# Token sums in bf16 one step later, and the last batch's inverse root ahead of its gathers: one core, two attention and expert layers

**Profiler page.** One profiled execution on the slowest core, in us unless ns is written; L12 is line 12 of the kernel. 1 busy time (PEld: TensorE's weight loads), 2 busy tenths in 40 slices (PEclk: granted clock), 3 DMA queues, 4 the chain that ended last, 5 costly groups with the idle time before them and its releaser, 6 DMA issues.

```text
span 578.6 us, 15144 instructions
## 1 busy us (share of the span) xinstructions
PE 430.3 (74%) x6377; PEld 311.4 (54%) x6382; DVE 390.6 (68%) x932; ACT 210.7 (36%) x247; POOL 138.1 (24%) x161
## 2 busy tenths in 40 slices
PE   3548857887878857876859766779998788978717
PEld 1425756665656523533435344647687665865514
DVE  6774886689666778988884878467466744453536
ACT  2313422676456623451152332014711353117312
POOL 4202123523210020312422120204222432101570
PEclk9956789989797857575685867559988988889957
DMA  8872057736671052031531410533434353140112
GB/s 244 234 193 102 9 142 216 223 105 178 202 172 52 10 133 59 24 106 29 150 94 36 104 35 5 172 79 102 163 105 116 115 190 102 55 108 17 33 43 73
DMA packets 46935, 62.61 MB, mean 108 GB/s; under 512 B 9266, under 2 KB 38578, under 8 KB 46610
## 3 DMA queue, kind: packets, MB, share of 16 engines
q1 hardware_dynamic: 38612, 33.25, 21.2%
q0 software_dynamic: 8256, 28.40, 16.9%
HBM read 39.15 MB, written 6.55 MB: 79 GB/s over the span
## 4 chain that ended last, share of the span: by engine, by line
PE 50%; DVE 29%; issue 8%; ACT 8%; POOL 3%; DMA 1%; SPq 0%; DVEq 0%; ACTq 0%
PE ps_turn L398 9%; PE ps_turn L386 5%; DVE tsum L1223 4%; DVE gm L1220 3%; PE ps_score L774 3%; POOL moe L1530 3%; PE ps_proj L820 3%; PE ps_score L748 2%; PE ps_turn L553 2%; PE ps_score L809 2%; PE ps_proj L791 2%; PE ps_proj L678 2%; ACT pT L958 2%; DVE turned L1273 2%; PE ps_proj L710 2%
## 5 line engine op out<-in xcount | busy, mean ns | idle before, releaser
L958 ACT ACTIVATE pT<-ps_score 128x1024 f32<-128x1024 f32 x64 | 65.3, 1024 | 148.1 <-PE ps_score L774 86.1
L398 PE MATMUL ps_turn<-wblock,xn 128*128 128x128 f32 x368 | 58.2, 324 | 9.8 <-ACT xn L412 9.1
L355 POOL DMA_INDIRECT xg<-rows,token_of x46 | 45.5, 989 | 72.0 <-DVE token_of L1156 52.0
L398 PEld LDWEIGHTS ps_turn<-wblock,xn 128*128 128x128 f32 x368 | 55.2, 237 | 11.8 <-ACT xn L412 10.8
L949 ACT ACTIVATE pT<-ps_score 128x1024 f32<-128x1024 f32 x32 | 32.7, 1023 | 73.0 <-PE ps_score L622 72.4
L363 POOL DMA_DIRECT2D wblock<-in_L_we x38 | 21.9, 577 | 148.0 <-issue 148.0
L1220 DVE TENSOR_REDUCE gm<-ps_score 128x8 f32<-128x1024 f32 x32 | 39.0, 1219 | 18.7 <-ACT pT L949 17.4
L386 PE MATMUL ps_turn<-xgT,wblock 128*128 128x128 f32 x368 | 48.1, 285 | 3.2 <-issue 3.2
L1324 DVE TENSOR_REDUCE gm<-ps_score 128x16 f32<-128x1024 f32 x32 | 38.9, 1216 | 15.6 <-PE ps_score L748 15.5
L386 PEld LDWEIGHTS ps_turn<-xgT,wblock 128*128 128x128 f32 x368 | 45.2, 199 | 5.6 <-issue 5.3
L1530 POOL DMA_INDIRECT moe<-sorted_y,pos x32 | 30.7, 960 | 53.7 <-DMA sorted_y<-ys 29.9
(11 more groups left out here) (279 smaller groups left out, 886.2 us busy)
## 6 DMA issues: line engine op xcount, KB each, us to landing
wblock<-in_L_we POOLq DMA_DIRECT2D x38, 578.0 KB
wblock<-in_L_we SPq DMA_DIRECT2D x8, 578.0 KB, 5.5
qT<-xs SPq DMA_DIRECT2D x24, 128.0 KB, 2.7
q2raw<-xn SPq DMA_DIRECT2D x24, 128.0 KB
sorted_y<-ys SPq DMA_DIRECT2D x22, 128.0 KB, 1.8
eq<-xs SPq DMA_DIRECT2D x18, 128.0 KB, 2.4
ek<-xl SPq DMA_DIRECT2D x18, 128.0 KB, 2.4
rows<-xn SPq DMA_DIRECT2D x8, 256.0 KB
```

The lines of the kernel that those rows point to most:

```text
L355: po.indirect_dma_start(out=xg[:, 2 * (g % 2) + n, :], out_offset=None, in_=rows[g // NG], in_offset=bass.IndirectOffsetOnAxis(ap=token_of ...
L398: ins = te.matmul(EX[:, n * P:(n + 1) * P], hT[:, n, c * P:(c + 1) * P], w2[:, 2 * (g % 2) + n, c * D:(c + 1) * D], start=(c == 0), stop=( ...
L958: nc.scalar.activation(pT[:, n % 2, :], SLOT[PLACE["p2", L, b, u]], ACT.Exp).then_inc(s.p, 1)
```

**Starting point.**

| what | value |
|---|---|
| time, median of 3 runs | 579.8 us (579.33 to 583.25) |
| the profiled execution: time | 580.29 us |
| its span on the core | 578.6 us |
| PE, DVE, ACT, POOL busy | 430.3, 390.6, 210.7, 138.1 us |
| mean granted clock of PE | 0.788 of full speed |

**Task.**

```python
xn = _layernorm(x)
s = _L0_attn_ref(xn, ...)      # windowed causal attention, 16 heads
g = _silu(_L0_ffn_ref(xn, ...))
x = x + s * g
xn = _layernorm(x)
s = _L1_attn_ref(xn, ...)      # windowed attention, then layer norm and an MLP with exact GELU
g = _silu(_L1_ffn_ref(xn, ...))
x = x + s * g
# in _L1_ffn_ref: every token goes through one of 8 experts
top_idx = jnp.argmax(gate_logits, axis=-1)
h = jax.nn.relu(x @ w1[e] + b1[e]); y = h @ w2[e] + b2[e]
# in _L1_attn_ref, after the attention: residual2 = out
h = gelu(layernorm(out) @ w1 + b1); return h @ w2 + b2 + residual2
```

**Change tried.** Five edits. (1) `lane_hot` and `tile_hot` become bf16. A token's number does not fit bf16, so it is split into the row within its block (`row`, 0 to 127) and 128 times the block's number (`step128`), which stand side by side in `tile_hot`: one product now gives 46 columns instead of 23, and `keep_tokens` copies them out of PSUM and adds the halves. (2) In `one_hots` one small operation goes (the subtraction of 1 is folded into the constants `lane` and `past`) and one of 128x368 comes (the second half). (3) `sum_tokens` and `keep_tokens` move by one step, to at(1, 1) and ROUTE_AT + 4; in at(1, 1) `keep_tokens` stands ahead of `reduce0`. `first_rows(1)` moves by one step too. (4) The four batches' last gathers move: batches 0 to 2 one to two steps earlier and with lower counts to wait for (28, 29, 30 weighings instead of 29, 30, 31), batch 3 to at(10, 3), behind `mlp_root(3)` of at(10, 2); `mlp_bias(3)` goes behind it. (5) The tanh of batch 3 goes from at(10, 3) to at(10, 7), behind the last GELU.

```diff
-LAST_GATHER = {at(9, 9): 5, at(9, 10): 6, at(10, 0): 7, at(10, 1): 8}
+LAST_GATHER = {at(9, 8): 0, at(9, 9): 1, at(9, 10): 2, at(10, 3): 3}
...
-        lane_hot = moe[:, :].rearrange("p (t k) -> p t k", t=NTT)
-        tile_hot = left[:, 0:NTT * NXT].rearrange("p (t j) -> p t j", j=NXT)
-        lane, tile_of = pickB, best
+        lane_hot = moe[:, 0:NTT * D // 2].bitcast(BF16).rearrange("p (t k) -> p t k", t=NTT)
+        tile_hot = left[:, 0:NTT * NXT].bitcast(BF16).rearrange("p (z t j) -> p z t j", z=2, j=NXT)
+        lane, tile_of, pos_tiles = pickB, best, pickA
+        tile_sums = flat(pick8)[:, 0:2 * NXT]
...
-                    ins = te.matmul(ED[:, 0:NXT], lane_hot[:, t, :], tile_hot[:, t, :], start=(t == 0), stop=(t == NTT - 1))
+                    ins = te.matmul(ED[:, 0:2 * NXT], lane_hot[:, t, :], tile_hot[:, :, t, :], start=(t == 0), stop=(t == NTT - 1))
...
-                    if s == at(1, 0):
+                    if s == at(1, 1):
                         sum_tokens(0)
-                    if s == ROUTE_AT + 3:
+                    if s == ROUTE_AT + 4:
                         sum_tokens(1)
...
                         join_tanh(1, 2)
+                    if s == at(10, 7):
                         join_tanh(1, 3)
...
-                st(nc.vector.tensor_reduce(tile_of[:, :], tile_hot, AX.X, ALU.add))
-                st(nc.vector.tensor_scalar(tile_of[:, :], tile_of[:, :], -1.0, None, ALU.add))
-                st(nc.vector.tensor_tensor(lane[:, :], lane[:, :], tile_of[:, :], ALU.subtract))
-                st(nc.vector.tensor_tensor(tile_hot, tile_no[:, None, :].broadcast_to([P, NTT, NXT]),
+                st(nc.vector.tensor_reduce(tile_of[:, :], hot, AX.X, ALU.add))
+                st(nc.vector.scalar_tensor_tensor(out=lane[:, :], in0=tile_of[:, :], scalar=-float(P), in1=posf[:, :],
+                                                  op0=ALU.mult, op1=ALU.add))
+                st(nc.vector.tensor_tensor(hot, W["past"][:, None, :].broadcast_to([P, NTT, NXT]),
                                            tile_of[:, :, None].broadcast_to([P, NTT, NXT]), ALU.is_equal))
-                st(nc.vector.tensor_tensor(tile_hot, tile_hot, W["token"][:, :, None].broadcast_to([P, NTT, NXT]), ALU.mult))
+                st(nc.vector.tensor_scalar(tile_hot[:, 1, :, :], hot, W["row"], None, ALU.mult))
+                st(nc.vector.tensor_tensor(hot, hot, step128[:, :, None].broadcast_to([P, NTT, NXT]), ALU.mult))
...
-                nc.vector.tensor_copy(token_of[:, :], ED[:, 0:NXT]).then_inc(r_tok, 1)
+                st(nc.vector.tensor_copy(tile_sums, ED[:, 0:2 * NXT]))
+                nc.vector.tensor_tensor(token_of[:, :], tile_sums[:, 0:NXT], tile_sums[:, NXT:2 * NXT], ALU.add).then_inc(r_tok, 1)
...
                         mlp_root(c)
-                        mlp_bias(c)
+                        if c < B - 1:
+                            mlp_bias(c)
...
                     if s in LAST_GATHER:
-                        po.wait_ge(g1.pv, NU * (B - 1) + LAST_GATHER[s])
-                        gather(1, LAST_GATHER[s] - 5)
+                        po.wait_ge(g1.pv, NU * (B - 1) + min(NU, 4 + LAST_GATHER[s]))
+                        gather(1, LAST_GATHER[s])
+                    if s == at(10, 3):
+                        mlp_bias(B - 1)
```

More of the change, by code:

```diff
@@ L33 @@
     "first": (("ident", P), ("L0_wqk", 2 * P), ("sel", 64), ("L0_gw", NE), ("L0_bqk", 2), ("L0_rms", 2)),
-    "second": (("iota8", NTT * NE), ("cnst", 2 * P + NTT + NXT + NE + NE * NE), ("lane", P), ("token", NTT), ("L0_gb", NE), ("L0_wv", 32), ("L0_bv", 32),
+    "second": (("iota8", NTT * NE), ("cnst", 2 * P + NTT + NXT + NE + NE * NE), ("lane", P), ("row", 1), ("past", NXT), ("L0_gb", NE), ("L0_wv", 32), ("L0_bv", 32),
                ("L0_wo", D), ("L0_bo", D), ("tab", 36)),
@@ L1141, in one_hots @@
             def one_hots():
-                st(nc.vector.tensor_scalar(lane[:, :], posf[:, :], 1.0 / P, None, ALU.mult))
-                st(nc.vector.tensor_tensor(tile_hot, lane[:, :, None].broadcast_to([P, NTT, NXT]),
+                hot = tile_hot[:, 0, :, :]
+                st(nc.vector.tensor_scalar(pos_tiles[:, :], posf[:, :], 1.0 / P, None, ALU.mult))
+                st(nc.vector.tensor_tensor(hot, pos_tiles[:, :, None].broadcast_to([P, NTT, NXT]),
                                            tile_no[:, None, :].broadcast_to([P, NTT, NXT]), ALU.is_ge))
-                st(nc.vector.tensor_reduce(tile_of[:, :], tile_hot, AX.X, ALU.add))
-                st(nc.vector.tensor_scalar(tile_of[:, :], tile_of[:, :], -1.0, None, ALU.add))
-                st(nc.vector.tensor_tensor(lane[:, :], lane[:, :], tile_of[:, :], ALU.subtract))
-                st(nc.vector.tensor_tensor(tile_hot, tile_no[:, None, :].broadcast_to([P, NTT, NXT]),
+                st(nc.vector.tensor_reduce(tile_of[:, :], hot, AX.X, ALU.add))
+                st(nc.vector.scalar_tensor_tensor(out=lane[:, :], in0=tile_of[:, :], scalar=-float(P), in1=posf[:, :],
+                                                  op0=ALU.mult, op1=ALU.add))
+                st(nc.vector.tensor_tensor(hot, W["past"][:, None, :].broadcast_to([P, NTT, NXT]),
                                            tile_of[:, :, None].broadcast_to([P, NTT, NXT]), ALU.is_equal))
-                st(nc.vector.tensor_tensor(tile_hot, tile_hot, W["token"][:, :, None].broadcast_to([P, NTT, NXT]), ALU.mult))
+                st(nc.vector.tensor_scalar(tile_hot[:, 1, :, :], hot, W["row"], None, ALU.mult))
+                st(nc.vector.tensor_tensor(hot, hot, step128[:, :, None].broadcast_to([P, NTT, NXT]), ALU.mult))
                 nc.vector.tensor_tensor(lane_hot, W["lane"][:, None, :].broadcast_to([P, NTT, P]),
@@ L1464, in vector_program @@
                         join_windows(b1 - 2, 3)
+                    if s == at(1, 1):
+                        keep_tokens(0)
                     if 0 <= b0 < B and k < NU:
@@ L1485, in vector_program @@
                         one_hots()
-                    if s == at(1, 0):
-                        keep_tokens(0)
-                    if s == ROUTE_AT + 3:
+                    if s == ROUTE_AT + 4:
                         keep_tokens(1)
@@ L1599, in gpsimd_program @@
                         clear_values(1)
-                    if s == ROUTE_AT + 4:
+                    if s == ROUTE_AT + 5:
                         first_rows(1)
                     if s in LAST_GATHER:
-                        po.wait_ge(g1.pv, NU * (B - 1) + LAST_GATHER[s])
-                        gather(1, LAST_GATHER[s] - 5)
+                        po.wait_ge(g1.pv, NU * (B - 1) + min(NU, 4 + LAST_GATHER[s]))
+                        gather(1, LAST_GATHER[s])
+                    if s == at(10, 3):
+                        mlp_bias(B - 1)
         def sync_program(sp):
@@ L1784, in shape_constants @@
     p = np.arange(P)
-    c["lane"] = np.tile(p / P, (P, 1)).astype(np.float32)
-    c["token"] = (p[:, None] + P * np.arange(NTT)).astype(np.float32)
+    c["lane"] = np.tile(p - P, (P, 1)).astype(np.float32)
+    c["row"] = p[:, None].astype(np.float32)
+    c["past"] = np.tile(np.arange(NXT) + 1.0, (P, 1)).astype(np.float32)
     for t in range(NT):
```

**Estimate beforehand.** No engine alone was taken to set the time; waits at two token sums and the end did. 580.3 - 7.5 (start) - 9.5 (second sum) - 6.8 (end) = 556.5 us; forecast 554 to 559.5, wider range 553 to 563.5.

**After the run.** Run time went down by 4.4%.

| | before | changed |
|---|---|---|
| time, median of 4 runs each on the same chip | 580.69 us (579.33 to 583.25) | 556.1 us (553.02 to 561.62) |
| ratio to before | | 0.956, 95% interval 0.950 to 0.961 |
| the profiled execution: time, span | 580.29, 578.6 us | 558.01, 556.3 us |
| PE, DVE, ACT, POOL busy | 430.3, 390.6, 210.7, 138.1 us | 421.9, 391.8, 210.3, 138.5 us |
| mean granted clock of PE | 0.788 | 0.791 |

The kernel is faster by 4.4%; 556.5 us were forecast. DVE, ACT and POOL do as much as before, PE 8.4 us less. The 22.3 us of span are therefore mostly waits, and to see which, I cut the span at six events that both timelines have.

What follows compares the result with a forecast made beforehand.

Steps and rivals of the forecast that it cites:

- The sum in bf16: Both token sums on PE: 1.7 us instead of 7.02, bounds 0.5 and 3.5 us.
- One-hots and `keep_tokens`: DVE at both sums: new one-hots take 0.2 us more (0 to 0.4), large comparison unchanged; `keep_tokens` gets a second operation.
- Start: First token sum: DVE's third pair of reductions starts at 47.7 instead of 55.21, 7.5 us less, carried over.
- Second sum: Weighing and last logits move ahead of the second token sum, so the projection starts 9.5 us earlier.
- the prediction's own figure (10.2): Gain at the second sum if the sum took 0.5 us, with DVE next to bound it.
- End: After the last batch's variance: POOL is free for the root, which starts at 553.25 instead of 560.04, 6.8 us less.
- The late tanh: Tanh of batch 3 behind the last GELU: adds nothing before the last output, with 0.1 us to spare.
- ran at low clock before and will again: PE part behind the root at the end: low clock as before, since PE idles ahead of it as before.
- Nothing fixed: Rival at the start: a load or later wait on another engine takes the 7.5 us; 564 us, chance 0.10.
- The clock did not stay low longer: Rival behind the second sum: PE's clock stays low longer, costing some 4 us; 560.5 us, chance 0.12.
- slowed expert groups: Rival in the expert stages: PE's clock tips low, 3.6 us more per group; up to 599 us, chance 0.02.

Runs made afterwards that it cites:

- e8_again: The changed kernel run once more, unedited, as a control: 558.0 us, ratio 0.958 to the kernel before.
- e2_sums: The kernel before with only the token-sum edits (bf16, one step later); gathers, bias and tanh as before: 561.63 us, ratio 0.959.
- e10_fill2: The changed kernel with 7 and 19 unused PE products in the end's idle stretches, plus two ahead of the MLP products: 553.45 us, one run.
- e3_bf16: The kernel before with bf16 one-hots and the two-part sum, sums at their old steps, end as before: 570.96 us, ratio 0.975.
- e4_steps: The kernel before with the token sums one step later, still in f32, end as before: 571.9 us, ratio 0.979.
- e1_tail: The kernel before with only the end's edits (gathers, root, bias, late tanh), old token sums: 577.6 us, ratio 0.984.
- e9_fill: The changed kernel with unused PE products, 7 ahead of the last projections and 19 ahead of the last transposes: 558.33 us, ratio 0.953.
- e7_warm: The changed kernel with unused PE products, 7 ahead of the last projections and 10 ahead of the last transposes: 559.3 us, ratio 0.954.

**Why the prediction was right.**

**The sum in bf16.** Priced 1.7 us, measured 0.80 us at 1.2 GHz, 0.05 us per product, at the second sum, and 0.57 us at 2.4 GHz at the first. This term was mis-sized. The bound from the weight load's own duration did not hold: the loads of this sum last as long as the one in the earlier trace rows, but they overlap each other. One line's instructions in the changed kernel:

```profile
L554 PEld LDWEIGHTS ps_turn<-left,moe x32: 95/102/118, 45.8 to 357.9; 128*128 128x128 bf16 x32
```

Sixteen of 0.102 us would be 1.6 us, in a sum that was over in 0.80. The f32 sum had shown this already: its loads last 332 ns each and follow each other every 0.22 us. The prediction read from the earlier trace rows that loads and products are both busy 6.9 us and did not look at the length of one load. From the page of the kernel before (group, busy us, mean ns):

```profile
L553 PEld LDWEIGHTS ps_turn<-left,moe 128*128 128x128 f32 x64 | 13.8, 332 | 13.9 <-DVE moe L1151 13.9
```

The Trainium skill (TensorE: Matmul & The Clock Gate, Weight-path perf modes) states that bf16 weights are read two at once, and the estimate made from it, about half of 1.7 us, agrees with the 0.80 us. That this reading is the reason is not shown here.

**One-hots and `keep_tokens`.** The added operation (line 1153) takes 0.32 us and the large comparison still 2.29, as left; the one-hots as a whole take 5.35 us instead of 5.21, 0.14 more where 0.2 were counted; the two operations of `keep_tokens` cost DVE 0.33 us at the start (47.91 to 48.24) where 0.4 were counted.

**Start.** 8.0 us for 7.5. The path was as told; DVE's two pairs take 4.85 us with `keep_tokens` between, and the sum is fully hidden behind the first of them. The 3.3 us by which hot 0 came later in this profile are the variation above: e8_again, e2_sums and e10_fill2 have 42.2 to 42.7 there, as before.

**Second sum.** 10.4 us for 9.5, close to the prediction's own figure (10.2) for a sum so short that DVE is next. The releaser of the 0.57 us wait is DVE's transpose, and e3_bf16 and e4_steps show both parts needed.

**End.** The root moved by 6.78 us for the 6.8 priced, and e1_tail gives 6.77 for the whole edit. The late tanh cost nothing, with the slack as thin as told: the first output half waited for the join (552.02, where PE had its half at 551.33), the second for PE by 0.26 us. What failed is the clause that the MLP's PE part "ran at low clock before and will again": its second half ran at 2.4 GHz, 1.4 us less. In e1_tail, with the same 4.41 us of idleness ahead, the products took 6.54 us; and with the old end and 10.3 us of idleness they took 5.66 to 5.76 in e2_sums, e3_bf16 and e4_steps. So the 8.1 us are 6.8 of the edit and 1.3 of a clock that rose earlier, in both profiles of the changed kernel. Why at that moment stays open; e9_fill and e10_fill2 show only that with the gap filled it stays up.

Nothing fixed took the start's gain: the first expert turn follows the third pair as before. The clock did not stay low longer than before by an amount that shows, and nothing near the 25 us and more of slowed expert groups came; that rival counts 23 groups, where 23 is the number of tiles and the groups are 24, which changes nothing.

**The sum of it.** The pieces changed by 26.5 us where 23.8 were priced, and the medians by 24.6. The prediction's 556.5 and the median of 556.1 agree better than the terms. In the profiled execution 2.7 us of under-priced gain stand against 3.3 us lost at the start and 0.9 us in the long stretches, which makes its 558.0 us; that the median fits the forecast to 0.4 us is luck. Whether the change costs 1 or 2 us in the long stretches stays open, since they vary by 6.

**What to carry to other kernels.**

Ask of a product that everybody waits for whether its neighbours in the engine's order need it; moving what doesn't into the wait ahead of it and shortening it are two gains that add up until another engine is next. When a short operation is taken out of a queue of transfers, look for the instruction on another engine that waits for those transfers: here 5.9 of 8.1 us hung on moving the tanh with the gathers. And bound a stream of weight loads by the spacing of starts, not by the duration of one.

**What the runs showed of the hardware.**

- A stream of 16 bf16 products of 128x46 with their weight loads took 0.80 us at 1.2 GHz and 0.57 us at 2.4; the f32 one of 128x23, 32 records, took 7.02 us at 1.2 GHz and 5.28 us where the clock was high for its first 1.8 to 2.3 us (e4_steps). The records of weight loads overlap: 0.102 us long at a spacing of 0.05 in bf16, 0.332 at 0.22 in f32.
- The clock of PE can fall in the middle of busy work: in e7_warm it was granted 1.00 through 2.2 us of idleness and the transposes after it, then 0.50 within the products. With that idle stretch filled (e9_fill) the same products ran at the high clock, 3.70 us for 5.40. How much idleness it takes is not shown: in e4_steps the clock fell within a busy f32 sum that had only 0.88 us of idleness right ahead of it.
- A DVE operation of 0.69 us took 1.91 to 1.92 while POOL added two f32 tiles of 128x512 (1.27 to 1.29 us), in every profile with the late bias; before it was another operation of DVE, 1.64 us beside 1.64 on POOL. The issue of a gather took 1.01 to 1.15 us beside DVE's joins and 0.94 to 0.97 for most of the others. That the one slows the other is not tested.
